# The stores of the expert tiles go out from ScalarE's queue in place of SyncE's

### What is the reference?

```python
x = x + attn_a(layernorm(x))     # delta rule with short convolutions, 16 heads
x = x + ffn(layernorm(x))
x = x + attn_b(layernorm(x))     # linear attention in chunks of 128, 16 heads
x = x + ffn(layernorm(x))

def ffn(x):                      # E = 8, F = 256, TOP_K = 2
    probs = softmax(xt @ Wg)
    topw, topi = top_k(probs, 2)
    topw = topw / topw.sum(-1)
    combine = (one_hot(topi, E) * topw[..., None]).sum(1)
    h = relu(einsum('nd,edf->enf', xt, W1))
    y = einsum('enf,efd->end', h, W2)
    return einsum('ne,end->nd', combine, y)
```

### What was edited?

`tile_store` moves from SyncE's program to ScalarE's. Its wait on `tile_out`, the addresses, the size and the semaphore that it raises stay. In SyncE's program the 56 calls are taken out and the rest keeps its order; in ScalarE's program the store of pair p stands at or shortly behind its `tile_take`, mostly with one other operation between them, in the order of the pairs.

```diff
         @block.sync
-            def tile_store(p):
-
-                g, k, wide = PAIRS_AT[p]
-                first = TILE * k
-                sp.wait_ge(tile_out, p + 1)
-                sp.dma_start(s_ys[g][first:first + TILE * wide].rearrange("(h p) d -> p h d", h=wide),
-                             ys[p % len(ys)][:, 0:D * wide].rearrange("p (h d) -> p h d", h=wide)).then_inc(tile_stored[p % len(ys)], 16)
...
             pads(4)
-            tile_store(40)
-            tile_store(41)
-            tile_store(39)
             tile_load(44)
             tile_load(45)
             tile_load(46)
             tile_load(47)
             tile_load(48)
-            tile_store(42)
-            tile_store(43)
             tile_load(49)
             tile_load(50)
-            tile_store(45)
             tile_load(51)
-            tile_store(44)
-            tile_store(47)
             tile_load(52)
-            tile_store(48)
-            tile_store(46)
             tile_load(53)
             tile_load(54)
-            tile_store(49)
             tile_load(55)
...
         @block.scalar
+            def tile_store(p):
+
+                g, k, wide = PAIRS_AT[p]
+                first = TILE * k
+                act.wait_ge(tile_out, p + 1)
+                nc.scalar.dma_start(s_ys[g][first:first + TILE * wide].rearrange("(h p) d -> p h d", h=wide),
+                                    ys[p % len(ys)][:, 0:D * wide].rearrange("p (h d) -> p h d", h=wide)).then_inc(tile_stored[p % len(ys)], 16)
...
             tile_take(52)
             tile_relu(53)
+            tile_store(52)
             tile_copy(54)
             tile_take(53)
             tile_relu(54)
+            tile_store(53)
             tile_copy(55)
             moe_split(6)
             tile_take(54)
             tile_relu(55)
+            tile_store(54)
             tile_take(55)
+            tile_store(55)
             moe_expert(6, 0)
```

More of the change, by code:

```diff
@@ L692, in _ @@
             tile_load(6)
[L693 to L696, removed]
             tile_load(7)
-            tile_store(4)
             pads(1)
@@ L704, in _ @@
             tile_load(11)
-            tile_store(5)
-            tile_store(6)
             tile_load(12)
@@ L710, in _ @@
             tile_load(15)
-            tile_store(8)
-            tile_store(7)
-            tile_store(9)
             load_mid(4)
@@ L717, in _ @@
             tile_load(18)
-            tile_store(10)
-            tile_store(11)
             tile_load(19)
-            tile_store(13)
             pads(2)
-            tile_store(14)
             tile_load(20)
-            tile_store(12)
             tile_load(21)
-            tile_store(15)
             load_mid(5)
             tile_load(22)
-            tile_store(18)
-            tile_store(17)
             store_sparse(6)
-            tile_store(16)
-            tile_store(19)
             tile_load(23)
@@ L737, in _ @@
             tile_load(25)
-            tile_store(20)
             tile_load(26)
             tile_load(27)
-            tile_store(21)
             tile_load(28)
@@ L746, in _ @@
             tile_load(31)
-            tile_store(22)
             load_mid(6)
-            tile_store(25)
-            tile_store(23)
-            tile_store(24)
             pads(3)
-            tile_store(27)
-            tile_store(26)
             tile_load(32)
@@ L760, in _ @@
             tile_load(36)
-            tile_store(28)
             tile_load(37)
             tile_load(38)
-            tile_store(31)
-            tile_store(32)
-            tile_store(29)
             tile_load(39)
-            tile_store(30)
             tile_load(40)
-            tile_store(33)
             tile_load(41)
@@ L773, in _ @@
             store_sparse(8)
-            tile_store(34)
-            tile_store(35)
-            tile_store(36)
             tile_load(43)
-            tile_store(37)
-            tile_store(38)
             pads(4)
-            tile_store(40)
-            tile_store(41)
-            tile_store(39)
             tile_load(44)
@@ L788, in _ @@
             tile_load(48)
-            tile_store(42)
-            tile_store(43)
             tile_load(49)
             tile_load(50)
-            tile_store(45)
             tile_load(51)
-            tile_store(44)
-            tile_store(47)
             tile_load(52)
-            tile_store(48)
-            tile_store(46)
             tile_load(53)
             tile_load(54)
-            tile_store(49)
             tile_load(55)
             store_sparse(9)
-            tile_store(50)
             store_sparse(10)
             store_sparse(11)
-            tile_store(51)
             store_sparse(12)
[L810 to L813, removed]
             store_sparse(13)
@@ L1560, in _ @@
             lin_outT(0)
+            tile_store(0)
             tile_relu(1)
@@ L1568, in _ @@
             moe_xfT(8)
+            tile_store(1)
             tile_relu(3)
@@ L1573, in _ @@
             lin_ktok(1, 1)
+            tile_store(2)
             lin_rstd(2)
@@ L1578, in _ @@
             tile_relu(4)
+            tile_store(3)
             tile_copy(5)
@@ L1584, in _ @@
             tile_relu(6)
+            tile_store(4)
             lin_exp(2)
@@ L1589, in _ @@
             lin_heads(2, 0)
+            tile_store(5)
             lin_rstdf(9)
@@ L1592, in _ @@
             tile_relu(7)
+            tile_store(6)
             lin_v(2)
             tile_take(7)
+            tile_store(7)
             moe_xfT(9)
@@ L1605, in _ @@
             tile_copy(10)
+            tile_store(8)
             lin_rstd(3)
@@ L1612, in _ @@
             lin_outT(2)
+            tile_store(9)
             lin_heads(3, 0)
@@ L1616, in _ @@
             tile_copy(12)
+            tile_store(10)
             lin_rstdf(10)
@@ L1624, in _ @@
             tile_relu(13)
+            tile_store(11)
             lin_ktok(3, 0)
@@ L1629, in _ @@
             moe_exp(10)
+            tile_store(12)
             tile_relu(14)
@@ L1634, in _ @@
             tile_copy(16)
+            tile_store(13)
             tile_relu(15)
@@ L1639, in _ @@
             tile_copy(17)
+            tile_store(14)
             lin_exp(4)
@@ L1644, in _ @@
             lin_heads(4, 0)
+            tile_store(15)
             tile_take(16)
             lin_rstdf(11)
+            tile_store(16)
             tile_relu(17)
@@ L1649, in _ @@
             tile_relu(18)
+            tile_store(17)
             lin_v(4)
@@ L1653, in _ @@
             moe_xfT(11)
+            tile_store(18)
             tile_relu(19)
@@ L1657, in _ @@
             tile_take(19)
+            tile_store(19)
             moe_exp(11)
@@ L1664, in _ @@
             lin_rstd(5)
+            tile_store(20)
             lin_xT(5)
@@ L1671, in _ @@
             tile_relu(22)
+            tile_store(21)
             tile_copy(23)
@@ L1675, in _ @@
             lin_rstdf(12)
+            tile_store(22)
             tile_copy(24)
@@ L1680, in _ @@
             tile_copy(25)
+            tile_store(23)
             tile_relu(24)
@@ L1685, in _ @@
             moe_exp(12)
+            tile_store(24)
             tile_relu(25)
@@ L1691, in _ @@
             tile_copy(28)
+            tile_store(25)
             tile_relu(27)
@@ L1698, in _ @@
             tile_take(27)
+            tile_store(26)
             tile_copy(30)
+            tile_store(27)
             lin_rstd(6)
@@ L1707, in _ @@
             lin_rstdf(13)
+            tile_store(28)
             tile_take(29)
             tile_copy(32)
+            tile_store(29)
             lin_exp(6)
@@ L1717, in _ @@
             lin_ktok(6, 0)
+            tile_store(30)
             lin_ktok(6, 1)
@@ L1722, in _ @@
             tile_take(31)
+            tile_store(31)
             tile_take(32)
             tile_copy(34)
+            tile_store(32)
             tile_relu(33)
@@ L1730, in _ @@
             tile_relu(35)
+            tile_store(33)
             tile_copy(36)
@@ L1735, in _ @@
             moe_xfT(14)
+            tile_store(34)
             tile_copy(37)
@@ L1739, in _ @@
             tile_copy(38)
+            tile_store(35)
             tile_take(36)
             tile_relu(37)
+            tile_store(36)
             tile_relu(38)
@@ L1744, in _ @@
             moe_exp(14)
+            tile_store(37)
             lin_xT(7)
@@ L1749, in _ @@
             tile_relu(39)
+            tile_store(38)
             tile_copy(41)
@@ L1753, in _ @@
             tile_take(40)
+            tile_store(39)
             lin_exp(7)
+            tile_store(40)
             tile_copy(42)
@@ L1758, in _ @@
             tile_copy(43)
+            tile_store(41)
             lin_heads(7, 0)
@@ L1763, in _ @@
             tile_relu(43)
+            tile_store(42)
             tile_copy(44)
             tile_take(43)
+            tile_store(43)
             tile_copy(45)
@@ L1772, in _ @@
             tile_copy(47)
+            tile_store(44)
             tile_relu(46)
```

(7 more changed lines are left out.)

### Where does the old version spend its time?

The page is one execution under the profiler, slowest core; times in us unless marked ns, Lnnn a source line. Parts: engine busy times, 40 slices in busy tenths (PEclk is TensorE's granted clock), DMA queues, the critical chain, the costliest instruction groups (busy, mean ns, idle before and its releaser), DMA issues. The chain is left out here.

```text
span 724.4 us, 17594 instructions
## 1 busy us (share of the span) xinstructions
PE 600.7 (83%) x5467; PEld 484.8 (67%) x5467; DVE 578.2 (80%) x1670; ACT 476.1 (66%) x1320; POOL 457.7 (63%) x522
## 2 busy tenths in 40 slices
PE   5826273997988979977688989989999999988897
PEld 4614152775866858756576668768887887967876
DVE  5468999988988989899999679888897888745345
ACT  3995559698797895957558658465574737463442
POOL 2018989798797998998928724425507632672644
PEclk9967577899999999999999999999999999999999
DMA  6341221313214122140020244445556645655732
GB/s 238 68 115 43 50 86 33 103 30 77 74 34 116 29 47 72 29 107 29 1 73 1 85 125 130 117 136 160 151 144 169 176 122 159 191 158 149 195 116 77
DMA packets 104688, 72.71 MB, mean 100 GB/s; under 512 B 44832, under 2 KB 92576, under 8 KB 104352
## 3 DMA queue, kind: packets, MB, share of 16 engines
q1 hardware_dynamic: 100000, 62.27, 30.5%
q0 software_dynamic: 4608, 9.45, 4.7%
HBM read 44.48 MB, written 27.20 MB: 99 GB/s over the span
## 5 line engine op out<-in xcount | busy, mean ns | idle before, releaser
L1928 PE MATMUL bank<-w,hid 128*128 128x128 f32 x768 | 98.3, 283 | 15.7 <-DVE x L2816 6.2
L1928 PEld LDWEIGHTS bank<-w,hid 128*128 128x128 f32 x768 | 93.9, 197 | 24.2 <-issue 16.0
L927 POOL TENSOR_TENSOR oq_mem<-hist_mem,q_t 128x384 f32<-128x384 f32 (+1 forms) x96 | 101.5, 1092 | 0.0
L1249 ACT ACTIVATE hid<-bank 128x512 f32<-128x512 f32 x112 | 62.2, 599 | 33.4 <-PE bank L1908 24.3
L2231 PE MATMUL bank<-w,wv 128*128 x428 | 60.2, 283 | 11.5 <-ACT wv L1426 10.5
L1906 PE MATMUL bank<-xT_h,w_h 128*128 128x512 f32 x112 | 50.4, 450 | 23.3 <-ACT hid L1249 16.6
L2684 DVE TENSOR_REDUCE hist_mem<-hist_mem 128x64 f32<-128x320 f32 x128 | 62.2, 486 | 3.4
L2231 PEld LDWEIGHTS bank<-w,wv 128*128 128x128 f32 x428 | 52.2, 191 | 18.4 <-issue 18.0
L2674 DVE TENSOR_REDUCE u<-prod_mem 128x32 f32<-128x288 f32 x128 | 57.7, 451 | 3.5
L1025 POOL DMA_INDIRECT qkv<-s_ys,back_at x32 | 30.4, 949 | 46.5 <-DMA s_ys<-q_t 22.9
L2666 DVE TENSOR_TENSOR prod_mem<-hist_mem,bank 128x256 f32<-128x256 f32 x128 | 54.0, 422 | 5.7 <-ACT bank L1138 0.4
(11 more groups left out here) (307 smaller groups left out, 1719.8 us busy)
## 6 DMA issues: line engine op xcount, KB each, us to landing
hid<-in_w SPq DMA_DIRECT2D x72, 128.0 KB
s_qkv<-qkv SPq DMA_DIRECT2D x24, 256.0 KB, 2.6
pin<-s_xs SPq DMA_DIRECT2D x71, 64.0 KB
pin<-s_qkv SPq DMA_DIRECT2D x16, 256.0 KB, 2.8
kk<-in_w SPq DMA_DIRECT2D x30, 128.0 KB
s_ys<-q_p SPq DMA_DIRECT2D x28, 128.0 KB
s_ys<-q_t SPq DMA_DIRECT2D x23, 128.0 KB
s_xs<-zeros SPq DMA_DIRECT2D x40, 64.0 KB
```

The source lines that it names most:

```text
L927: tt(oq[:, :, j, :, 0:HD], s_at, bc(turned[:, n, j // 2, j % 2], 2, HD), ALU.mult).then_inc(o_part, 1)
L1249: nc.scalar.activation(hid[:, e % 2, f], bank[:, ZB + f, :], ACT.Relu).then_inc(hid_ready, 1)
L1928: last = nc.tensor.matmul(bank[:, y_bank(e, wide), tokens], hid[:, e % 2, f, tokens], w2[:, e, f], start=(f == 0), stop=(f == FC - 1))
```

### How fast was the old version?

| | |
|---|---|
| median of 3 runs | 730.18 us (728.68 to 730.21) |
| the profiled execution | 726.12 us, span 724.4 us |
| busy, share of the span | PE 83%, DVE 80%, ACT 66%, POOL 63% |
| chain that ended last | PE 28%, ACT 7%, DVE 7%, SyncE's queue 4% |
| 400 to 636 us, 236 us | PE busy 225.18, ACT 140.31, DVE 193.25 |
| 644 to 682 us, 38 us | PE busy 32.35, ACT 19.19, DVE 20.04 |
| 682 to 693 us, 11 us | PE busy 8.53, ACT 5.27, DVE 3.17 |

### What was predicted before the run?

It took SyncE's load queue to bound the last group, and TensorE, partly waiting for ScalarE, the earlier pairs: 730.2 us less 3 gained plus 1 lost gives 728.2 us, range 723.0 to 734.0.

### What happened to the run time?

About level: a run takes 0.33% more time than it did.

| | before | after |
|---|---|---|
| median of 28 runs | 729.52 us | 732.23 us |
| ratio | | 1.0033 (95%: 1.0023 to 1.0042) |
| profiled execution | 726.12 us, span 724.4 us | 730.41 us, span 728.7 us |

The two profiled executions lie 4.3 us apart and the medians 2.7 us: a profile is one execution, and executions of one kernel spread over 4 to 5.5 us. The profiled execution of before was faster than all 28 timed ones (the fastest took 726.70 us), so a difference between the two traces is larger than one between typical executions. A ratio stands as it was recorded, with its interval, and is not exactly the quotient of the two medians (1.0037 here).

The account below looks back on a forecast made before the run.

Parts of the forecast that it names:

- 3 us won at the end of the routed part: Pairs 44 to 55, about 644 to 679 us: SyncE's queue without stores issues loads earlier, 3 us gained.
- 1 us lost before it: Pairs 0 to 43: store issues on ScalarE delay copies TensorE needs, less loads no longer queued behind stores; 1 us lost.
- one in ten of the 44 early issues stands in front of a copy that TensorE needs, 1.8 us: Pairs 0 to 43: most issues fall into ScalarE's idle time; 4 at 0.45 us each delay needed copies, 1.8 us.
- The issue's own price: ScalarE was assumed to pay SyncE's 0.45 us per store issue, 20 us for the stores of pairs 0 to 43.
- The forecast's warning: Strongest opposite case: a third of 44 issues precede awaited copies, 6.5 us lost against 3 gained, 733.7 us; slower 0.30.
- seven stores stand in the chain, so the load of pair 53 goes out 3.4 us earlier and 3 us are gained: Last group, SyncE's queue: seven stores between loads take 3.4 us with gaps; removing them gains 3 us.
- A store in the run of pairs at the end mostly hid: After pair 53, pairs follow every 2.8 us through TensorE and ScalarE, where a store can hide.
- the three stores ahead of the last group's first load were worth nothing: Last group's first load also waits for the last scatter, 0.2 us even behind these stores, so removing them gains nothing.

### Why was the prediction wrong?

It forecast 728.2 us, a gain of 0.2%, as 3 us won at the end of the routed part less 1 us lost before it. The kernel became 0.33% slower (732.23 against 729.52 us). Both terms were mis-sized. With the stores of pairs 0 to 43 alone on ScalarE the kernel took 1.0035 (1.0019 to 1.0051) of the time before, some 2.6 us lost and not 1; with those of pairs 44 to 55 alone it took 0.9989 (0.9976 to 1.0003), at most 1.7 us won by the interval and not 3.

**The cause of the slowdown.** The kernel became slower because ScalarE's issues of the stores hold up the operations written behind them, and TensorE waits for some of these. ScalarE's issue of a store takes 0.37 us (median of 56; 21.7 us in all), and an operation written behind it that could have started earlier starts only 0.05 to 0.13 us after the issue's end. Where the operation in front runs for about 0.6 us, all of that or all but 0.14 us passes unseen; where it is a copy of 0.37 us or less, or the very copy that the store waits for, the next operation is held, unless it has to wait for another engine anyway. In the change's profile 23 of the 56 issues held one, by 7.6 us in sum. One of them took 1.05 us, held its follower by 0.81 us, and TensorE fell back by 1.0 us right behind it, the largest single step but for the one of the clock below; it ended together with an issue of SyncE's that ran beside it, and why it took so long is not shown. That the held operations are the cause, and not the emptied queue of SyncE, was shown by moving the stores alone: with the same 56 issues on ScalarE, all but the last two behind an operation of about 0.6 us, the kernel took 0.9980 (0.9964 to 0.9996) of the time before; as changed 1.0033 (1.0023 to 1.0042); and with each store directly behind its copy, where 37 operations were held by 19.2 us in sum, 1.0151 (1.0117 to 1.0186).

**The step "one in ten of the 44 early issues stands in front of a copy that TensorE needs, 1.8 us".** It was drawn from ScalarE's idle share (140 of 236 us busy), and idle share does not tell it. The engine runs its program in order, in bursts of operations back to back, and the stores stood inside the bursts, since a store follows a copy and copies come in bursts. With only the stores of pairs 0 to 43 on ScalarE, 21 of the 44 held an operation, by 7.0 us, and the kernel took 1.0035 of the time before. The forecast had seen TensorE wait for ScalarE, the condition under which such holds reach the end, and priced it too low. The issue's own price, taken from SyncE as 0.45 us, was near (0.37 us). The forecast's warning, that a third of the 44 issues would stand in front of an awaited copy and cost 6.5 us against 3 won, gave 733.7 us and came near the measured 732.23 by luck in part: the holds were that many and more, but of their 7.0 us some 2.6 reached the end by the timed runs, and the 3 us were not won.

**A second price that was not in the sum.** The held operations at 533 to 541 us left TensorE idle for 1.40 us in front of a group of matmuls, 1.05 before, and right behind that the granted clock was half, 1.2 GHz of 2.4, from 546.84 to 550.25 us. The chain of waits of before through these matmuls:

```profile
545.08 1.15 PE bank L2231 x8
546.23 1.02 PE bank L2103 x16
547.25 0.37 PE bank L2201 x2
```

The chain of after through the same ones:

```profile
546.24 1.55 PE bank L2231 x8
547.79 1.92 PE bank L2103 x16
549.70 0.62 PE bank L2201 x2
```

0.40, 0.90 and 0.25 us, 1.5 us in all, were added by the clock. With four of the stores in front of it moved, the clock stayed full there. Two more profiles show the same fall at the same matmuls, both of kernels in which these four stores stand as in the change or directly behind their copies: 0.50 from 549.90 to 553.30 us with pairs 0 to 43 alone on ScalarE, and 0.50 from 553.40 to 556.70 us with each store directly behind its copy. None of the others does. The timed executions tell only their mean granted clock: 0.9484 over the 11 with pairs 0 to 43 alone on ScalarE, 0.9502 over the 28 of before beside them and 0.9502 over the 12 with the stores behind long operations. By estimate one such fall takes 0.0023 off that mean (half the clock for 3.41 us of 730), so most executions seem to have had one more; where it lay is not shown.

**The step "seven stores stand in the chain, so the load of pair 53 goes out 3.4 us earlier and 3 us are gained".** The load did go out earlier, first before, then after:

```profile
678.69 0.90 SPq L638 DMA_DIRECT2D y_even<-s_xs  x2
676.63 0.85 SPq L638 DMA_DIRECT2D y_even<-s_xs  x2
```

That is 2.1 us earlier, although everything else ran more than 4 us later by then. But the 3 us did not come, and TensorE's row of before, the transposes of pair 53 for which that load brings the rows, already said so:

```profile
681.93 0.41 PE L2201 MATMUL bank<-ident,y_even 128*128 128x128 f32 x2 [0.53 <-DMA y_even<-s_xs]
```

TensorE had been idle for 0.53 us when the load landed; until then it had other work. The chain of waits follows the releaser that came last, and it followed SyncE's queue back for 35 us, but the engines' own chain through the same 35 us was only half a microsecond shorter. With the change the chain there runs through TensorE and ScalarE alone, and TensorE's lag behind the profile of before shrank from 4.6 to 3.9 us at these transposes and stood at 4.1 at the matmuls right behind them: 0.5 us gained, which is the idle time. It shrank by the same 0.5 us with the stores of pairs 44 to 55 alone on ScalarE, with no stores on either engine, and even with these stores still in SyncE's queue and the first 44 on ScalarE, where TensorE came 8 us later than before and the load 6.4 us later. So 0.5 us is all that this wait held.

**The sum in the traces.** TensorE's lag behind the profile of before went from -0.3 us at 396 us to 4.3 us at the last dense round, 4.6 us: 1.5 from the clock, less 0.5 from the wait that is gone, which leaves 3.6 for the 7.6 us of held operations and for small differences. This is one pair of executions; the medians differ by 2.7 us.

**What held.** A store in the run of pairs at the end mostly hid, as the last group's two held operations of 0.4 us show. That the three stores ahead of the last group's first load were worth nothing was not tested alone; it fits that SyncE, with its stores gone, waited 29.8 us for the tables of the routed tiles in place of 6.3.

The Trainium skill, on the page "DMA: Bandwidth & Descriptors", section "Issuing engines are not separate DMA queues", says that starting DMAs on several engines saves only the sequencer's time for the issue. The traces agree: SyncE saved 0.42 to 0.47 us a store, and ScalarE paid 0.37 us. The page calls that time usually small relative to the DMA; in this kernel it decided the outcome.

### What carries over to other kernels?

When an engine that computes also issues a DMA, count the issue as an operation in its program (0.37 us here) and place it directly behind an operation that runs longer than it, never behind the copy whose result it sends or behind a short one. Before pricing a stretch of the chain at its full length, look at the idle time in front of the instruction that the chain releases: here it was what that branch gave back (0.53 us idle, 0.5 us gained), however long the branch. Judge room on an engine by the gaps at the places where work is put, not by its busy share over the stretch.

### What did the runs show of the hardware that was not expected?

An issue behind a copy on the same engine costs more than its own length. With each store directly behind its copy, from the profile of that kernel:

```profile
541.52 0.37 ACT L1370 COPY q_p<-bank 128x256 f32<-128x256 f32 x1 [1.33 <-PE bank L2231]
541.93 0.37 ACTq L1377 DMA_DIRECT2D s_ys<-q_p  x1
542.40 0.60 ACT L1362 ACTIVATE wv<-bank 128x512 f32<-128x512 f32 x1 [0.50 <-ACT q_p L1370]
542.89 0.58 ACT L1330 COPY v_bd<-bank 64x512 f32<-64x512 f32 x1
```

The copy ends at 541.89, the issue runs from 541.93 to 542.30, and the relu starts at 542.40: 0.50 us of idle for an issue of 0.37, and the overlap of about 0.1 us with which ScalarE's operations otherwise follow each other, as the last two rows do, is lost too. Behind a longer operation the issue cost nothing (from the profile with the stores behind long operations):

```profile
541.81 0.60 ACT L1339 COPY hist_mem<-bank 128x512 f32<-128x512 f32 x1
541.84 0.34 ACTq L1377 DMA_DIRECT2D s_ys<-q_t  x1
542.28 3.31 ACT L1320 ACTIVATE prod_mem<-prod_mem,head_mask 128x256 f32<-128x256 f32 x8
```

The Trainium skill's page "Advanced Engine Details and Errata", section "Sequencer Loop", says that other engine instructions can be read and queued while the sequencer executes a control instruction. Whether a DMA issue counts as one, the page does not say, and no row shows what was queued. In the first rows the relu did not start before the issue had ended; in the second, the copy that stood in front of the issue ran on beside it.
